# Attention and routed experts on one core: a reordered stretch between routing and experts, and a split tail

### What does this kernel compute?

```python
x = x + tanh(g_xattn) * xattn(layernorm(x), ctx)       # 8 x 256 tokens of 128
# experts, on xf = layernorm(x).reshape(2048, 128)
probs = softmax(xf @ Wg)
vals, idx = top_k(probs, 2);  w = vals / (sum(vals) + 1e-9)
# a pick is kept while its expert has fewer than CAPACITY = 256 picks
combine = sum over k of w[:, k] * kept one_hot(idx[:, k])
for e in range(8):
    h = gelu(xf @ W1[e] + b1[e])                       # 128 -> 512
    out = out + combine[:, e][:, None] * (h @ W2[e] + b2[e])
x = x + tanh(g_ffn) * out
```

### Which lines change?

In the routing, the product `tile_hot` moves from VectorE to GpSimd (`slots_hot`), the weights' denominators move ahead of the table's reading, and the scatter addresses move behind the weights. The warming matmuls between the stages change in number. Two of the four `late_lanes` move into the experts. At the end, the loads of the scattered results and the stores alternate between SyncE's and ScalarE's DMA queues, and the last of the four output chunks is added and stored in two halves, each with a PSUM bank of its own.

```diff
+    PIECES = tuple((c * CT, (c + 1) * CT) for c in range(CHUNKS - 1)) + ((T - CT, T - CT // 2), (T - CT // 2, T))
...
-        late_bank = [bank[0], bank[2], bank[1], bank[3]]
+        late_bank = [bank[0], bank[2], bank[1], bank[3], bank[4]]
...
+        def load_picks(queue, c):
+            ts = slice(c * CT, (c + 1) * CT)
+            queue.dma_start(picked_y[c], pick_rows[:, ts, :, :]).then_inc(picked_loaded[c], 16)
+
+        def store_out(queue, n):
+            t0, t1 = PIECES[n]
+            queue.wait_ge(result_ready, n + 1)
+            queue.dma_start(out[PAD + t0 * P:PAD + t1 * P, :].rearrange("(t p) d -> p t d", p=P),
+                            result[:, t0:t1, :]).then_inc(out_stored, 16)
...
 (sync)
-            for c in range(CHUNKS):
-                load_picks(c)
-            for c in range(CHUNKS):
-                store_out(c)
-            sp.wait_ge(out_stored, 16 * CHUNKS)
+            for c in range(0, CHUNKS, 2):
+                load_picks(sp, c)
+            for n in range(0, len(PIECES), 2):
+                store_out(sp, n)
+            sp.wait_ge(out_stored, 16 * len(PIECES))
 (gpsimd)
+            def slots_hot():
+                pool.wait_ge(half_hot_ready, 1)
+                for u in range(ST):
+                    last = pool.tensor_tensor(by_half(tile_hot)[:, :, :, u, :], hot_of,
+                                              half_hot[:, :, u, :].unsqueeze(2).broadcast_to([P, QUADS, E, QUAD]), ALU.mult)
+                last.then_inc(tile_hot_ready, 1)
...
             weights()
+            slots_hot()
 (scalar, after the experts)
+            act.wait_ge(scattered, 16 * SCATTERED)
+            for c in range(1, CHUNKS, 2):
+                load_picks(act, c)
+            for n in range(1, len(PIECES), 2):
+                store_out(act, n)
 (tensor)
-            keep_warm(6, P)
+            keep_warm(4)
             count(B - 1)
-            keep_warm(8)
+            keep_warm(12)
...
             last.then_inc(table_psum, 1)
-            keep_warm(12)
+            keep_warm(15)
...
             last.then_inc(weight_psum, 1)
-            keep_warm(3)
...
-                if e == E - 1:
-                    last.then_inc(late_psum, 1)
+                    if e == E - 1 and t == t1 - 1:
+                        last.then_inc(late_psum, 1)
 (vector)
+            dve.wait_ge(exp_sum_ready, 1)
+            dve.wait_ge(exp_top_ready, 1)
+            dve.scalar_tensor_tensor(out=w_den[:, :], in0=exp_sum[:, :], scalar=WEIGHT_EPS, in1=exp_top[:, :],
+                                     op0=ALU.mult, op1=ALU.add).then_inc(w_den_ready, 1)
+            dve.wait_ge(w_den_ready, 1)
+            dve.reciprocal(w_den[:, :], w_den[:, :]).then_inc(weight_step, 1)
             dve.wait_ge(table_psum, 1)
...
             dve.tensor_tensor(gather_at[:, :], second_row[:, :], table_ps[0], ALU.add).then_inc(gather_at_ready, 1)
-            (empty, pick_row, empty_row, scatter_at, first: moved behind weight_hot)
...
-            for u in range(ST):
-                last = dve.tensor_tensor(by_half(tile_hot)[:, :, :, u, :], hot_of,
-                                         half_hot[:, :, u, :].unsqueeze(2).broadcast_to([P, QUADS, E, QUAD]), ALU.mult)
-            last.then_inc(tile_hot_ready, 1)
...
-            for i in range(LATE):
-                late_lanes(i)
+            late_lanes(0)
+            late_lanes(1)
...
                 if e < 2 * LATE:
+                    if e % 2 == 0 and e >= 4:
+                        late_lanes(e // 2)
                     find_late(e // 2, e % 2)
...
-            add_late_experts(CHUNKS - 1)
+            for n in range(CHUNKS - 1, len(PIECES)):
+                add_late_experts(n)
```

More of the change, by code:

```diff
@@ L231, in build @@
         cum_psum, route_step, token_of_ready = sem("cum_psum"), sem("route_step"), sem("token_of_ready")
+        half_hot_ready = sem("half_hot_ready")
         warm_ready, exp_top_ready = sem("warm_ready"), sem("exp_top_ready")
@@ L264, in build @@
         weight_ps = weight_bank[:, 0:TOP_K * SPLIT * SLOT_TILES].rearrange("p (k s j) -> p k s j", k=TOP_K, s=SPLIT)
-        late_bank = [bank[0], bank[2], bank[1], bank[3]]
+        late_bank = [bank[0], bank[2], bank[1], bank[3], bank[4]]
+        picks_of = onehot[:, :, :, :].rearrange("p t k e -> p (t k) e")
+        hot_of = picks_of.rearrange("p (g q) e -> p g e q", q=QUAD)
+        in_quads = lambda a: a.rearrange("p (g q) -> p g q", q=QUAD)
+        quads = lambda a, m: in_quads(a).unsqueeze(2).broadcast_to([P, QUADS, m, QUAD])
+        by_half = lambda a: a[:, :, :, :].rearrange("p g (e u) q -> p g e u q", u=ST)
+        def load_picks(queue, c):
[6 more added lines that the diff above has]
+                            result[:, t0:t1, :]).then_inc(out_stored, 16)
         block = ctx.enter_context(nc.Block())
@@ L306, in _ @@
                 store_rows(b0, b1)
[L308 to L316, removed]
-            sp.wait_ge(scattered, 16 * SCATTERED)
-            for c in range(CHUNKS):
-                load_picks(c)
-            for c in range(CHUNKS):
-                store_out(c)
-            sp.wait_ge(out_stored, 16 * CHUNKS)
+            sp.wait_ge(scattered, 16 * SCATTERED)
+            for c in range(0, CHUNKS, 2):
[3 more added lines that the diff above has]
+            sp.wait_ge(out_stored, 16 * len(PIECES))
         @block.gpsimd
@@ L832, in add_late @@
                     pe.wait_ge(late_hot_ready, 2 * (tiles[-1] + 1))
-                for t in range(CT):
+                for t in range(c * CT, (c + 1) * CT):
+                    n = [t0 <= t < t1 for t0, t1 in PIECES].index(True)
+                    t0, t1 = PIECES[n]
                     for i in tiles:
                         for part in range(SPLIT):
-                            last = pe.matmul(late_bank[c][:, t * D:(t + 1) * D], late_hot[i][:, c * CT + t, :],
-                                             late_part[:, i, part, :], start=(t == 0 and i == 0 and part == 0),
-                                             stop=(t == CT - 1 and i == LATE - 1 and part == SPLIT - 1))
-                if e == E - 1:
-                    last.then_inc(late_psum, 1)
+                            last = pe.matmul(late_bank[n][:, (t - t0) * D:(t - t0 + 1) * D], late_hot[i][:, t, :],
+                                             late_part[:, i, part, :], start=(t == t0 and i == 0 and part == 0),
+                                             stop=(t == t1 - 1 and i == LATE - 1 and part == SPLIT - 1))
+                    if e == E - 1 and t == t1 - 1:
+                        last.then_inc(late_psum, 1)
             add_late(E - 2, 0)
@@ L994, in _ @@
                     route_onehot(r)
[L996 to L1000, removed]
             numbers_of = quads(token_no[:, :, :].rearrange("p t k -> p (t k)"), E)
@@ L1033, in _ @@
                                                     op0=ALU.mult, op1=ALU.add))
-            n_half = chain(dve.tensor_tensor(half_hot[:, :, :, :],
-                                             half_iota[:, :, :].unsqueeze(1).broadcast_to([P, QUADS, ST, QUAD]),
-                                             quads(upper[:, :], ST), ALU.is_equal))
+            dve.tensor_tensor(half_hot[:, :, :, :], half_iota[:, :, :].unsqueeze(1).broadcast_to([P, QUADS, ST, QUAD]),
+                              quads(upper[:, :], ST), ALU.is_equal).then_inc(half_hot_ready, 1)
             for g in range(0, QUADS, 2):
@@ L1043, in _ @@
                 if g == 0:
-                    dve.wait_ge(route_step, n_half)
+                    dve.wait_ge(half_hot_ready, 1)
                     dve.wait_ge(token_of_ready, 2)
@@ L1055, in _ @@
             dve.tensor_tensor(gather_at[:, :], second_row[:, :], table_ps[0], ALU.add).then_inc(gather_at_ready, 1)
[L1057 to L1066, removed]
-            weight = w_top[:, :, :].rearrange("p t k -> p (t k)")
-            for u in range(ST):
-                last = dve.tensor_tensor(by_half(tile_hot)[:, :, :, u, :], hot_of,
-                                         half_hot[:, :, u, :].unsqueeze(2).broadcast_to([P, QUADS, E, QUAD]), ALU.mult)
-            last.then_inc(tile_hot_ready, 1)
[L1074 to L1079, removed]
+            weight = w_top[:, :, :].rearrange("p t k -> p (t k)")
             dve.wait_ge(weight_step, 1)
@@ L1096, in _ @@
                                   ALU.mult).then_inc(weight_hot_ready, 1)
+            dve.wait_ge(gather_at_ready, 1)
+            n_empty = chain(dve.tensor_scalar(empty[:, :], gather_at[:, :], 0.0, None, ALU.is_equal))
+            n_pick_row = chain(dve.scalar_tensor_tensor(out=pick_row[:, :], in0=gather_at[:, :], scalar=float(TOP_K),
+                                                        in1=second[:, :], op0=ALU.mult, op1=ALU.add))
+            dve.wait_ge(route_step, n_empty)
+            n_empty_row = chain(dve.tensor_tensor(empty_row[:, :], empty[:, :], pad_row[:, :], ALU.mult))
+            dve.wait_ge(route_step, n_empty_row)
```

(15 more changed lines are left out.)

### What does the profiler show before the change?

How to read it: one execution, slowest core, us unless ns; L and a number is a source line. 1 busy time by engine, 2 the same in 40 slices (tenths; PEclk the granted TensorE clock), 3 DMA queues, 4 the chain that set the end, 5 groups by cost and what they waited for, 6 DMA issues and landing times.

```text
span 124.2 us, 2327 instructions
## 1 busy us (share of the span) xinstructions
PE 100.0 (81%) x778; PEld 80.0 (64%) x778; DVE 75.8 (61%) x277; ACT 54.6 (44%) x136; POOL 67.3 (54%) x113
## 2 busy tenths in 40 slices
PE   5599978899999889677340099399999999999980
PEld 1257644587979869252320078379888988799980
DVE  0059999558787799989902100258655775877531
ACT  1377776976799657700000123024764457500000
POOL 7965997955987774504878787014653446000000
PEclk9999999999999999999997555959999999999999
DMA  2999999990023915650333333101010110495225
GB/s 69 210 329 364 339 332 332 332 323 24 3 81 91 282 61 169 181 165 0 108 103 107 104 99 112 42 0 42 21 48 21 42 42 21 111 383 208 86 91 169
DMA packets 20893, 17.53 MB, mean 141 GB/s; under 512 B 1233, under 2 KB 18002, under 8 KB 20882
## 3 DMA queue, kind: packets, MB, share of 16 engines
q1 hardware_dynamic: 19154, 14.05, 36.6%
q0 software_dynamic: 1152, 2.89, 7.4%
q10 hardware_dynamic: 576, 0.46, 1.6%
HBM read 11.36 MB, written 6.03 MB: 140 GB/s over the span
## 4 chain that ended last, share of the span: by engine, by line
PE 42%; DVE 21%; another core or an unknown queue 13%; ACT 6%; DMA 6%; issue 4%; POOL 4%; SPq 1%; DVEq 0%; ACTq 0%
PE bank L815 11%; PE bank L796 11%; PE bank L836 9%; DMA x_in<-in_x 6%; DVE shared L872 3%; PE bank L673 3%; DVE stats L855 2%; PE bank L662 2%; ACT probs L518 2%; DVE x L911 1%; PE bank L768 1%; PE bank L786 1%; POOL rstd L411 1%; PE bank L695 1%
## 5 line engine op out<-in xcount | busy, mean ns | idle before, releaser
L796 PE MATMUL bank<-xeT,w 128*128 128x256 f32 x64 | 18.7, 444 | 9.8 <-DVE xeT L1122 9.8
L583 ACT ACTIVATE hid<-bank,keys_in 128x256 f32<-128x256 f32 x32 | 13.2, 470 | 22.5 <-PE bank L796 20.5
L796 PEld LDWEIGHTS bank<-xeT,w 128*128 128x128 f32 x64 | 13.5, 221 | 12.2 <-issue 8.1
L442 POOL DMA_INDIRECT shared<-tokens,gather_at x16 | 15.6, 973 | 9.5 <-DVE gather_at L1055 5.0
L456 POOL DMA_INDIRECT picks<-ys,scatter_at x12 | 11.7, 973 | 16.1 <-DVE ys L1143 14.3
L815 PE MATMUL bank<-w,hid 128*128 128x128 f32 x128 | 17.2, 288 | 0.3 <-ACT hid L583 0.2
L815 PEld LDWEIGHTS bank<-w,hid 128*128 128x128 f32 x128 | 15.9, 201 | 2.0 <-issue 1.6
L1122 DVE COPY xeT<-bank 128x256 f32<-128x256 f32 x8 | 3.4, 424 | 19.7 <-remote 11.5
L573 ACT ACTIVATE weighed_b<-b_all,slot_weight 128x128 f32<-128x128 f32 x16 | 5.5, 396 | 15.5 <-DVE slot_weight L1115 15.5
L631 PE MATMUL bank<-warm_up,ones 128*128 128x512 f16 (+1 forms) x38 | 10.0, 391 | 1.5 <-POOL warm_up L329 1.5
L673 PE MATMUL bank<-v,probsT 128*128 128x128 f32 x64 | 8.5, 276 | 0.3 <-DVE x L911 0.3
(11 more groups left out here) (146 smaller groups left out, 214.2 us busy)
## 6 DMA issues: line engine op xcount, KB each, us to landing
w<-in_W SPq DMA_DIRECT2D x4, 512.0 KB, 7.7
w<-in_W SPq DMA_DIRECT2D x8, 256.0 KB, 7.2
x_in<-in_x SPq DMA_DIRECT2D x4, 256.0 KB, 7.1
picks<-zeros SPq DMA_DIRECT2D x2, 512.0 KB, 6.7
tokens<-x SPq DMA_DIRECT2D x2, 512.0 KB, 3.2
tokens<-rows SPq DMA_DIRECT2D x2, 512.0 KB, 3.1
picks<-x SPq DMA_DIRECT2D x2, 512.0 KB, 4.5
v<-picks SPq DMA_DIRECT2D x2, 512.0 KB, 4.1
```

The source lines that it names most:

```text
L442: pool.indirect_dma_start(out=xe[:, j, :], out_offset=None, in_=tokens[:, :], in_offset=bass.IndirectOffsetOnAxis(ap=gather_at[:, j:j + 1] ...
L583: last = act.activation(hid[:, e % 2, c, :], up_bank[e % 2][c // 2][:, c % 2 * CAPACITY:(c % 2 + 1) * CAPACITY], ACT.Gelu_apprx_tanh, bias ...
L796: last = pe.matmul(up_bank[e % 2][c // 2][:, c % 2 * CAPACITY:(c % 2 + 1) * CAPACITY], w1[:, e, c * P:(c + 1) * P], xeT[:, e % 2, :], star ...
```

### How long did it take before?

| | us |
|---|---|
| median of 3 runs (lowest, highest) | 126.17 (126.11, 127.09) |
| the profiled execution | 126.28 |
| its span, first to last instruction | 124.2 |
| TensorE busy | 100.0 (81%) |
| VectorE busy | 75.8 (61%) |
| GpSimd busy | 67.3 (54%) |
| ScalarE busy | 54.6 (44%) |

### Did it help?

The edit cost 1.3% of the run time.

The changed kernel took 127.64 us (median of 10 runs, 125.92 to 128.45) against 126.13 us of the kernel before (124.47 to 127.09): 1.0131 times the time before, 95% interval 1.0067 to 1.0195. Timed again in a second comparison, it was 1.0044 (1.0000 to 1.0087). So it is slower by about 0.4 to 1.3%, and not faster. Some executions of every kernel fall into a slower state: the ratios leave these out, while the first profile of the changed kernel and that of the gathers in two groups are of such executions.

A forecast was written before the change was run, and what follows sets the result against it. It took two VectorE waits without a named engine, TensorE idle in them, then gapless TensorE work from the third expert to bound the kernel. Sum: 126.2 - 2.0 (earlier weights) - 0.5 (end) = 123.7 us, range 118.0 to 126.3.

The forecast's parts named there:

- the weights of the slots would be ready 2.0 us earlier: Between slot numbers and weights: VectorE's work there goes away, so split weights and all behind them come 2.0 us earlier.
- the case in which VectorE's two long waits there are tied to the gathers: Waits before weight sum (4.95 us) and second expert's activations (8.68 us): gathers' start unmoved, second wait ends where it did.
- one of three: The two VectorE waits: follow in order (2.0 us gained), are tied to the gathers, or vanish (7 us more free).
- the warming matmuls that are added: Extra warming matmuls fill a gap of 2.7 us only; the idle stretch that costs the clock lies behind them.
- The slot product goes to GpSimd: Between slot numbers and weights: the product of 1.10 us leaves VectorE for GpSimd, part of the 2.0 us gain.
- The statement that their start does not move: At the gathers: their start stays where it was, said in the case of waits tied to them.
- the prediction's way to slower: Before the first gather: GpSimd's product takes over 5 us, gathers start 1.5 us later, 127.5 us; slower by over 1%: 0.11.
- 0.5 us at the end: At the kernel's end: halved last addition saves 0.35 us, half-size last store about 0.15 us.
- The 0.15 us for the smaller store: At the kernel's end: the last store, half as large, saves about 0.15 us.

### Why was the prediction wrong?

**The main cause.** The prediction was 123.7 us; measured were 127.64 us, and 126.51 us in the second comparison. Most of its gain, 2.0 of 2.5 us, was one step: the weights of the slots would be ready 2.0 us earlier, and slot weights, first experts and all that stands behind them would follow in order. That step failed. The change does start the up products of the first two experts earlier, by 6.2 and 9.7 us, but this is worth nothing, because TensorE's results get through only slowly until the gathers have landed. In the changed kernel expert 0's 16 down matmuls end at about 70.9 us by the records, and VectorE can use their result only at 80.46; expert 1's gelu waits 11.21 us, until 81.20 us, where it came at 82.32 before. The last gather's transfer ends at about 80.3 us. In five profiles with the changed order of the weights, the held result of expert 0 comes 0.1 to 1.5 us after that transfer's end. With GpSimd pausing after eight of the 16 gathers, the same result was used 0.04 us after its matmuls, and expert 2's down product began at 78.61 us, not at 88.07. (The kernel as a whole then took 0.9905 of the time before, since the wait came back under the second gathers and the piled-up scatters.)

What is left of the lead, 1.98 us, goes in the restart: TensorE has idled, and expert 1's down product runs 3.75 us at half clock (granted clock 0.50, 1.2 instead of 2.4 GHz) where it took 1.95 us at full clock before, and part of expert 2's up product runs at half clock too. The kernel before pays its restart one product earlier, in expert 1's up product (3.55 us). With 18 warming matmuls in the idle stretch the kernel took 0.9947 of the time before, against 1.0044 without them.

**How far the weights moved.** The split weights were ready 1.1 us earlier against the routing's end, not 2.0, since the slower token product pushes the table back. The prediction named the case in which VectorE's two long waits there are tied to the gathers, and took it for one of three, without taking it into its sum. It was the one that holds, except that the gathers' start did move. Nor does the lead of 6.2 us come from the weights alone: in the kernel before, three warming matmuls stand between the weights' matmuls and expert 0's transposes, and the tokens are copied 3.52 us after the weights' sum starts (70.83 - 67.31); without the three, 0.59 us (64.67 - 64.08). The prediction looked at the warming matmuls that are added, and not at these. What leaving them out does by itself was not tested.

**"The slot product goes to GpSimd", as a plain saving.** This was the second failed step. The price was looked for in GpSimd's own time: only a product of over 5 us would delay the gathers. It took 1.91 us, and GpSimd was idle for 3.97 us after it. But VectorE's token product, on the way to the slot numbers, runs at the same moment and went from 0.49 to 1.57 us; so the gathers start 1.12 us later. The statement that their start does not move was wrong. With the product back on VectorE and all else changed, the token product took 0.49 us, expert 1's gelu came 30.10 us behind the routing's end instead of 30.85, and the kernel took 0.990 of the time before. The Trainium skill says in "SBUF — State Buffer", section "Who interferes with whom", that a VectorE instruction with two SBUF inputs contends with a GpSimd instruction that reads SBUF, and calls the port pair that they share an exclusive lock; 1.57 against 0.49 us agrees. That the prediction's way to slower ended at 127.5 us, close to 127.64, is luck: it wanted a product of over 5 us, and 1.5 us on top of 126.2 is 127.7. And a later start of the gathers need not cost time: in the kernel before with only the product moved to GpSimd they start 1.25 us later and the split weights are ready 0.23 us later, and it took 0.984 of the time before.

**"0.5 us at the end."** Not found. The last addition ends 0.27 us earlier (121.19 against 121.46 us, both after a last matmul that ends at 120.65), but the span ends at 124.4 instead of 124.2: the last two half stores, one on each queue, took 2.2 and 2.8 us to land, where a whole chunk took 2.3 us. The 0.15 us for the smaller store were an estimate that no row showed.

**What stays open.** How the indirect DMAs slow TensorE's results, and why some matmuls in the same stretch are not slowed (in the changed kernel the signals from 66 to 70 us came within a us; with the gathers in two groups, expert 2's result was used 0.04 us after its matmuls while the second gathers were being issued), was not found. It even differs between executions of one program: in the two profiles of the changed kernel and in the two with warming matmuls, which are the same up to there, the copy of expert 1's transposed tokens comes 19.4, 19.5, 21.0 and 23.8 us behind the routing's end. The result of expert 0 comes at 30.0 to 31.0 us in all four. So it can't be said from these runs which order of the work will fall well: the product moved alone gave 0.984, all but the product 0.990, and the whole change 1.004 and 1.013.

### What carries over to other kernels?

A long wait in the chain that has no named engine is not a slack to be filled by starting earlier: find what it ends with, for instance by pausing the suspected traffic, before moving work in front of it. When work goes to an idle engine, price what runs beside it, not the idle time. And where an engine waits several us in front of a dense stretch, the restart at half clock is part of the price of the wait.

### What did the runs show that was not expected?

While GpSimd issues indirect DMAs one after the other, TensorE can be as slow as one finished matmul per 0.70 us. In the kernel before, four starts on other engines that wait for TensorE show it (timeline, 60.5 to 72 us, and 68 to 90 us):

```profile
67.31 0.26 DVE L1110 TENSOR_REDUCE slot_weights<-bank 128x32 f32<-128x96 f32 x1 [4.97 <-remote]
...
70.83 0.42 DVE L1122 COPY xeT<-bank 128x256 f32<-128x256 f32 x1 [2.78 <-remote]
```

```profile
73.63 0.84 ACT L583 ACTIVATE hid<-bank,keys_in 128x256 f32<-128x256 f32 x2 [4.79 <-PE bank L796]
...
76.47 0.84 ACT L583 ACTIVATE hid<-bank,keys_in 128x256 f32<-128x256 f32 x2 [2.00 <-issue]
...
79.96 0.42 DVE L1122 COPY xeT<-bank 128x256 f32<-128x256 f32 x1 [8.71 <-remote]
```

They are 3.52, 2.80 and 2.84 us apart, with five, four and four matmuls between them: 0.70 us each. With 36 warming matmuls put into the stretch, six of these started in 4.24 us, 0.71 us each. It is no fixed pace: the next start here, which needs two more matmuls, comes 3.49 us later (79.96), and in the kernel with only the product moved the same five matmuls took 2.89 us and the second four 4.26 us. The matmuls' own rows hide this, since the records end where a model puts the end: the transposes that VectorE copies at 70.83 us stand in the trace at 63.17 us, 0.38 us long. The Trainium skill says in "Perfetto Trace Analysis", section "Tensor Engine Instruction (MATMUL, LD_WEIGHTS)", that the reported end of a matmul is estimated and that its signal is sent only when PSUM has acknowledged the writes; that fits a record that ends 7 us before its signal, but that section of the Trainium skill tells of no such delay. The Trainium skill also says in "SBUF — State Buffer", section "Who interferes with whom", that TensorE never waits on anyone and that DMA contends with no engine. That speaks of SBUF's ports; taken as a rule for the whole engine it is not what these runs show.

Scatters in pairs, with over 1 us between the pairs, did not show the slow pace: from 90 us on the experts of both kernels follow every 3.97 us.
